# GAT layer on 8 cores: first load split and cut, mask order, gather buffer filled by VectorE, keys by pairs of quarters, product in its own bank

**Profile.** How to read it: one execution, slowest core, us unless ns; L and a number is a source line. 1 busy time by engine, 2 the same in 40 slices (tenths; PEclk the granted TensorE clock), 3 DMA queues, 4 the chain that set the end, 5 groups by cost and what they waited for, 6 DMA issues and landing times.

```text
span 175.8 us, 2302 instructions; the slowest of 8 cores (172.1 to 175.8 us)
## 1 busy us (share of the span) xinstructions
PE 113.5 (65%) x527; PEld 64.2 (37%) x528; DVE 107.1 (61%) x495; ACT 116.5 (66%) x175; POOL 99.8 (57%) x194
## 2 busy tenths in 40 slices
PE   0027753767977268268289699859687597498630
PEld 0011111144512033034155354527436387377420
DVE  0039979989881862788292689763789857207310
ACT  7045654899586199198848999999974334474520
POOL 8996003500526577878858777788743386862410
PEclk9999999999555558957957956999969858858985
DMA  4699999999999999999999999941000010101000
GB/s 125 190 291 338 316 360 337 335 349 339 345 322 316 362 337 307 321 339 309 314 345 347 319 323 315 351 164 44 11 0 2 13 34 18 37 14 29 16 17 26
DMA packets 7766, 38.14 MB, mean 217 GB/s; under 512 B 1650, under 2 KB 2846, under 8 KB 3524
## 3 DMA queue, kind: packets, MB, share of 16 engines
q1 hardware_dynamic: 6440, 35.81, 59.9%
q0 software_dynamic: 1248, 2.12, 5.5%
q10 hardware_dynamic: 60, 0.03, 0.1%
HBM read 37.82 MB, written 0.52 MB: 218 GB/s over the span
## 4 chain that ended last, share of the span: by engine, by line
DVE 27%; POOL 21%; PE 14%; ACT 12%; issue 11%; DMA 10%; SPq 1%; DVEq 0%; POOLq 0%; ACTq 0%
POOL work L616 11%; ACT mask_ring L691 5%; DMA work<-x,idx 5%; DVE V L845 5%; DMA a_sb<-a 5%; PE bank L1280 4%; POOL root L628 4%; ACT work L714 3%; DVE top L875 3%; PE bank L1293 2%; DVE cand L879 2%; DVE no_edge L1050 2%; PE bank L1270 2%; PE bank L1196 2%; PE bank L1299 1%
## 5 line engine op out<-in xcount | busy, mean ns | idle before, releaser
L691 ACT ACTIVATE mask_ring<-adj_ring,neg_half 127x2048 bf16<-127x2048 int32 (+1 forms) x33 | 65.1, 1994 | 15.8 <-DMA adj_ring<-adj 9.1
L1196 PE MATMUL bank<-mask_ring,pack_w 128*128 128x512 bf16 x128 | 48.1, 513 | 19.8 <-ACT mask_ring L691 13.7
L616 POOL DMA_INDIRECT work<-x,idx x39 | 40.8, 1046 | 16.1 <-issue 9.8
L1196 PEld LDWEIGHTS bank<-mask_ring,pack_w 128*128 128x128 bf16 x128 | 12.9, 120 | 43.3 <-ACT mask_ring L691 22.3
L714 ACT ACTIVATE work<-work,shift,root 128x128 f32<-128x128 f32 x39 | 16.4, 483 | 6.8 <-POOL shift L630 6.7
L1270 PE MATMUL bank<-xT,w_z 128*128 128x384 f32 (+2 forms) x26 | 15.5, 689 | 1.0 <-issue 1.0
L1280 PE MATMUL bank<-diag,work 127*128 127x127 f32 (+2 forms) x78 | 13.9, 323 | 3.5 <-POOL diag L657 2.5
L845 DVE MAX8 V<-bank 128x8 f32<-128x64 f32 (+2 forms) x72 | 15.1, 282 | 0.8 <-PE bank L1196 0.6
L1280 PEld LDWEIGHTS bank<-diag,work 127*128 127x128 f32 x78 | 12.9, 241 | 6.0 <-issue 4.2
L964 DVE BATCH_NORM_STATS2 bn<-work 128x6 f32<-128x128 f32 x39 | 8.7, 278 | 7.9 <-DMA work<-x,idx 7.9
L976 DVE TENSOR_SCALAR_CACHE_REDUCE work<-bank,s_own 128x384 f32<-128x384 f32 (+2 forms) x13 | 8.0, 613 | 8.6 <-PE bank L1271 8.6
(11 more groups left out here) (162 smaller groups left out, 221.8 us busy)
## 6 DMA issues: line engine op xcount, KB each, us to landing
adj_ring<-adj SPq DMA_DIRECT2D x32, 1024.0 KB, 23.5
adj_ring<-adj_heavy SPq DMA_DIRECT2D x1, 1024.0 KB, 6.4
work<-x,idx POOLq DMA_INDIRECT x39, 7.0
x_own<-x_rows SPq DMA_DIRECT2D x1, 576.0 KB, 16.3
out<-x_own SPq DMA_DIRECT2D x7, 63.5 KB
mask_ring<-cell_no ACTq DMA_DIRECT2D x7, 4.0 KB
w_sb<-w SPq DMA_DIRECT2D x1, 64.0 KB, 5.6
wT<-work SPq DMA_DIRECT2D x4, 1.5 KB
```

Of the source, the lines that this page charges most:

```text
L616: pool.indirect_dma_start(out=G[:, e, :], out_offset=None, in_=x[:, :], in_offset=bass.IndirectOffsetOnAxis(ap=idx[:, e:e + 1], axis=0), b ...
L691: nc.scalar.activation(mask_ring[rows, q % RING, :], adj_ring[rows, q % RING, :], ACT.Sign, bias=neg_half[rows, 0:1]).then_inc(act_mask, 1)
L1196: last = nc.tensor.matmul(bank, pack_w[:, c * (QC // CELLS) + k, :] if t else heavy_w[:, k, :], of_bank(mask_ring[:, q % RING, k * CELLS:( ...
```

**Starting point.**

| | us |
|---|---|
| median of 3 runs | 175.89 |
| lowest, highest | 175.69, 177.01 |
| the profiled execution's own time | 177.61 |
| its span on the slowest core (core 2) | 175.8 |
| spans of all eight cores | 172.1 to 175.8 |

**Task.**

```python
x, adj: (8192, 128) float32, (8192, 8192) int32     # adj is sparse, its first rows are the fullest
h = relu(layernorm(x, axis=-1))                     # eps 1e-5
u = h @ W                                           # W (128, 128)
e = leaky_relu((u @ a[:128])[:, None] + (u @ a[128:])[None, :], 0.2)
valid = (adj > 0) & (u.sum(axis=1) != 0)[None, :]
att = where(valid, softmax(where(valid, e, -1e9), axis=1), 0)
L, top = valid.sum(axis=1), att.max(axis=1)
A = where(att >= 1e-4, att, 0) * L[:, None]
A = where((top > 1e-4)[:, None], A, 0)
out = x + elu(u + A @ u)
```

**Change tried.**

- The first load of tile 0 comes as two DMAs, without the half of 96 partitions that is padding; VectorE writes -1 in that half of the mask, and ScalarE's mask of tile 0 becomes two instructions. The small loads of W and a come after the first light tile, and the stages that use them ("weights") after the first packs. The DMAs that write the last row of the mask ring come after ScalarE's first mask.
- GpSimd no longer fills the gather's buffer G with ramps (39 blocks); it makes one ramp and VectorE copies it into all. VectorE's constants move behind its keys 2.
- The quarters of a tile are laid out anew: quarters 0 and 1 give one bank of packed numbers, quarters 2 and 3 the other, so that one half's keys are taken after two quarters. Two banks hold packed numbers in place of three, and the free one holds the product with W, so "sums" no longer waits for the ELU before.
- The order tables are new: in ScalarE's the masks of tiles 7 and 8 stand ahead of more chunk work, in GpSimd's gathers 2 to 6 stand ahead of root 0, on VectorE "room" stands behind ranks 7 and 8, on TensorE lists 11 and 12 stand further forward.
- "stats" waits for each block of a gather by itself; "room" takes 6 instructions in place of 20; the flag is turned and counted before the last product.

```diff
+WIDE = sum(rows * spread for rows, spread in SPREADS if spread > min(spread for _, spread in SPREADS))
-HALVES = 3
+HALVES = 2
-VECTOR_ORDER = """keys 0, keys 1, decode 0, own 0, bounds 0, keys 2, keys 3, decode 1, rank 0, keys 4, keys 5, pick 0,
-                  decode 2, bounds 1, rank 1, pick 1, bounds 2, stats 0, keys 6, pick 2, rank 2, keys 7, pick 3, pick
-                  4, stats 1, pick 5, z 0, pick 6, stats 2, keys 8, keys 9, decode 3, stats 3, stats 4, bounds 3, z 1,
-                  max 0, z 2, inv 0, keep 0, rank 3, keys 10, keys 11, rank 4, stats 5, stats 6, pick 7, z 3, pick 8,
-                  z 4, max 1, keys 12, keys 13, decode 4, inv 1, keep 1, bounds 4, z 5, stats 7, rank 5, stats 8, pick
-                  9, elu 0, keys 14, keys 15, rank 6, z 6, max 2, pick 10, inv 2, z 7, max 3, keep 2, stats 9, inv 3,
...
+VECTOR_ORDER = """keys 0, keys 1, decode 0, keys 2, consts 0, own 0, keys 3, decode 1, bounds 0, rank 0, keys 4,
+                  bounds 1, rank 1, pick 0, keys 5, pick 1, decode 2, pick 2, keys 6, bounds 2, weights 0, stats 0,
+                  pick 3, keys 7, pick 4, stats 1, rank 2, weights 1, pick 5, keys 8, stats 2, pick 6, stats 3, keys
+                  9, decode 3, keys 10, bounds 3, stats 4, stats 5, rank 3, stats 6, z 0, pick 7, rank 4, keys 11,
+                  pick 8, z 1, max 0, keys 12, inv 0, keep 0, stats 7, z 2, keys 13, decode 4, stats 8, bounds 4, keys
+                  14, z 3, rank 5, rank 6, pick 9, z 4, pick 10, max 1, keys 15, z 5, inv 1, keep 1, z 6, max 2, stats
+                  9, keys 16, stats 10, keys 17, decode 5, z 7, bounds 5, inv 2, elu 0, keep 2, rank 7, rank 8, pick
+                  11, max 3, z 8, max 4, inv 3, pick 12, z 9, inv 4, max 5, keep 3, elu 1, keep 4, inv 5, stats 11,
+                  keep 5, room 0, elu 2, z 10, max 6, stats 12, inv 6, keep 6, elu 3, z 11, max 7, elu 4, inv 7, keep
+                  7, z 12, max 8, elu 5, inv 8, keep 8, elu 6, flags 0, count 0, elu 7, elu 8"""
-SCALAR_ORDER = """mask 0.0, mask 1.0, mask 1.1, mask 1.2, mask 1.3, mask 2.0, mask 2.1, own_norm 0, mask 2.2, mask
-                  2.3, own_T 0, mask 3.0, own_y 0, mask 3.1, mask 3.2, mask 3.3, not 1, mask 4.0, not 2, norm 0, mask
-                  4.1, turned 0, mask 4.2, mask 4.3, mask 5.0, norm 1, mask 5.1, turned 1, norm 2, mask 5.2, turned 2,
-                  mask 5.3, exp 0, norm 3, mask 6.0, turned 3, att 0, mask 6.1, att 1, norm 4, mask 6.2, turned 4,
-                  norm 5, mask 6.3, norm 6, turned 5, mask 7.0, turned 6, exp 1, not 3, sums 0, not 4, mask 7.1, mask
-                  7.2, mask 7.3, att 2, elu 0, norm 7, mask 8.0, mask 8.1, turned 7, att 3, mask 8.2, att 4, exp 2,
-                  mask 8.3, norm 8, exp 3, not 5, not 6, sums 1, norm 9, turned 8, elu 1, norm 10, turned 9, att 5,
...
+SCALAR_ORDER = """mask 0.0, cells 0, mask 1.0, mask 1.1, mask 1.2, mask 1.3, mask 2.0, mask 2.1, own_norm 0, mask 2.2,
+                  mask 2.3, mask 3.0, mask 3.1, not 1, mask 3.2, mask 3.3, mask 4.0, mask 4.1, not 2, mask 4.2, own_T
+                  0, mask 4.3, mask 5.0, own_y 0, mask 5.1, norm 0, mask 5.2, turned 0, norm 1, norm 2, mask 5.3, norm
+                  3, norm 4, mask 6.0, turned 1, not 3, mask 6.1, mask 6.2, turned 2, exp 0, mask 6.3, not 4, norm 5,
+                  mask 7.0, turned 3, mask 7.1, turned 4, norm 6, att 0, mask 7.2, norm 7, mask 7.3, turned 5, not 5,
+                  not 6, norm 8, exp 1, turned 6, att 1, mask 8.0, mask 8.1, mask 8.2, mask 8.3, att 2, turned 7, norm
+                  9, sums 0, att 3, norm 10, exp 2, turned 8, elu 0, att 4, turned 9, not 7, sums 1, not 8, exp 3, att
+                  5, exp 4, att 6, elu 1, turned 10, exp 5, sums 2, att 7, elu 2, att 8, sums 3, exp 6, norm 11, sums
...
-POOL_ORDER = """over 0, own 0, over 1, over 2, gather 0, gather 1, clamp 2, root 0, gather 2, gather 3, gather 4,
-                root 1, root 2, gather 5, over 3, gather 6, root 3, root 4, clamp 3, scale 0, clamp 4, root 5, root
-                6, gather 7, gather 8, over 4, scale 1, clamp 5, clamp 6, root 7, root 8, gather 9, finish 0, gather
...
+POOL_ORDER = """over 0, own 0, over 1, gather 0, gather 1, over 2, gather 2, clamp 2, gather 3, gather 4, gather 5,
+                gather 6, root 0, root 1, root 2, clamp 3, root 3, over 3, clamp 4, root 4, gather 7, gather 8, root
+                5, root 6, root 7, scale 0, over 4, root 8, clamp 5, clamp 6, gather 9, gather 10, scale 1, root 9,
...
-                  turn 9, z 8, turn 10, att 6, bounds 5, z 9, att 7, sums 2, lists 11, product 2, att 8, z 10, sums 3,
-                  lists 12, product 3, att 9, sums 4, product 4, sums 5, turn 11, product 5, att 10, z 11, turn 12,
-                  sums 6, z 12, product 6, att 11, sums 7, product 7, att 12, sums 8, product 8"""
+                  bounds 5, sums 1, lists 11, z 8, lists 12, att 5, z 9, att 6, product 1, turn 10, sums 2, att 7,
+                  product 2, z 10, att 8, sums 3, product 3, sums 4, att 9, turn 11, sums 5, z 11, product 4, turn 12,
+                  att 10, z 12, product 5, sums 6, att 11, product 6, sums 7, att 12, product 7, flag 0, sums 8,
+                  product 8"""
...
+        ramp = work[:, 2 * NLIST * P:2 * NLIST * P + D]
-        sought, xT_ps, z_ps, att_ps, summed = banks[HALVES:8]
+        sought, xT_ps, z_ps, att_ps, summed, product_ps = banks[HALVES:8]
         acc = summed[:, 0:P]
-        y_ps = summed[:, P:2 * P]
+        y_ps = product_ps[:, 0:P]
...
-            eng.wait_ge(adj_in[q % RING], 16 * (q // RING + 1))
+            eng.wait_ge(adj_in[q % RING], 16 * (q // RING + (2 if q % RING == 0 else 1)))
...
-            sp.dma_start(adj_ring[:, 0, :], adj_heavy).then_inc(adj_in[0], 16)
-            sp.dma_start(w_sb[:, :], w).then_inc(w_in, 16)
-            sp.dma_start(a_sb[:, 0:1], a[D:2 * D, :]).then_inc(w_in, 16)
-            sp.dma_start(a_sb[:, 2:3], a[0:D, :]).then_inc(w_in, 16)
+
+            sp.dma_start(adj_ring[WIDE:P, 0, :], adj_heavy[WIDE:P, :]).then_inc(adj_in[0], 16)
+            sp.dma_start(adj_ring[0:WIDE, 0, 0:CELLS], adj_heavy[0:WIDE, 0:CELLS]).then_inc(adj_in[0], 16)
...
+                    sp.dma_start(w_sb[:, :], w).then_inc(w_in, 16)
+                    sp.dma_start(a_sb[:, 0:1], a[D:2 * D, :]).then_inc(w_in, 16)
+                    sp.dma_start(a_sb[:, 2:3], a[0:D, :]).then_inc(w_in, 16)
...
+            pool.iota(ramp, pattern=[[1, D]], base=0, channel_multiplier=0, allow_small_or_imprecise_dtypes=True).then_inc(ramp_ready, 1)
...
-            o.then(pool.iota(G[:, :, :], pattern=[[0, NLIST], [1, D]], base=0, channel_multiplier=0, allow_small_or_imprecise_dtypes=True))
...
+                if j == 0:
+                    pool.wait_ge(G_filled, 1)
-                        bounds_check=last_node, oob_is_err=False).then_inc(gathered[j], 16)
+                        bounds_check=last_node, oob_is_err=False).then_inc(gathered[e], 16)
...
+            def cell_rows(_):
+
+                act.wait_ge(pack_ready, PACK_CONSTS)
+                for slot in range(1, RING):
+                    half, second = divmod((slot - 1) % QUARTERS, 2)
+                    numbers = cell_no[2:4, :] if second else cell_no[0:4, half * BANK:(half + 1) * BANK]
+                    last_row = mask_ring[SPARE:P, slot, :].rearrange("p (k c) -> p k c", k=numbers.shape[0])
+                    act.dma_start(last_row, numbers).then_inc(cells_in, 16)
+                    if slot == 1:
+                        act.wait_ge(row_filled, 5)
+                        act.dma_start(pack_w[SPARE:P, :, :], cell_row[:, :, :]).then_inc(cells_in, 16)
 
             def make_mask(t, c):
                 q = quarter_no(t, c)
                 wait_adj(act, q)
-                rows = slice(0, SPARE if t else P)
+                if t == 0:
+                    nc.scalar.activation(mask_ring[:, 0, 0:CELLS], adj_ring[:, 0, 0:CELLS], ACT.Sign, bias=neg_half[:, 0:1])
+                    act.wait_ge(bare_ready, 1)
+                    nc.scalar.activation(mask_ring[WIDE:P, 0, CELLS:], adj_ring[WIDE:P, 0, CELLS:], ACT.Sign,
+                                         bias=neg_half[WIDE:P, 0:1]).then_inc(act_mask, 1)
+                    return
+                rows = slice(0, SPARE)
                 nc.scalar.activation(mask_ring[rows, q % RING, :], adj_ring[rows, q % RING, :], ACT.Sign,
                                      bias=neg_half[rows, 0:1]).then_inc(act_mask, 1)
...
-                dve.wait_ge(packed_ready, quarter_no(t, QUARTERS - 1 if t else 0) + 1)
+                dve.wait_ge(packed_ready, quarter_no(t, 2 * bk + 1 if t else 0) + 1)
...
-                dve.wait_ge(gathered[j], 16 * count)
                 for e in range(e0, e0 + count):
+                    dve.wait_ge(gathered[e], 16)
                     o.then(nc.vector.bn_stats(bn[:, e, :], G[:, e, :]))
...
-                for n, tiles in enumerate(GROUPS):
-                    of = slice(tiles[0], tiles[-1] + 1)
```

(99 more changed lines are left out.)

108 lines of the change are left out of this document (43 added, 65 removed).

**After the run.** The kernel now needs 1.7% more time.

| | kernel before | kernel after |
|---|---|---|
| median of 4 runs, us | 176.45 | 179.49 |
| lowest, highest | 175.69, 177.14 | 179.02, 179.61 |
| span of the slowest core | 175.8 (core 2) | 177.7 (core 1) |
| spans of all cores | 172.1 to 175.8 | 170.3 to 177.7 |

The change makes the kernel slower: the ratio after/before is 1.0169, 95% interval 1.0112 to 1.0225. The slowest core is core 1 or 3 in all four runs of after; in the two profiled executions the median core went from 173.55 to 172.7 us. Executions in which the cores of one die ran at a lower granted clock and ended later are left out of every comparison with the kernel before.

A forecast was written before the change was run, and what follows sets the result against it. Bounds: the adjacency stream until about 115 us, then a 60 us chain through four engines, none full. Sum: masks 4, stream 1, "room" and product's bank 2, lists 1 to 2; 175.9 less 8 is about 168 us, range 162.5 to 174.5.

The forecast's parts named there:

- The first gather 3 us earlier: Start of the kernel: taking out both early waits counted for 3 us, though VectorE's new fill of G costs some microseconds.
- the two waits that the forecast counted at the start: Before the first keys at 17.62 us: 8.25 us for the small load of a, 3.62 us for constants on VectorE.
- Gathers 2 to 6 ahead of root 0 bring the middle up to 8 us earlier: Middle, GpSimd: gather 2, at 60.90 us before, could start from about 52; no gain by itself, as the stream still ends near 114.
- The stream ends about 1 us earlier: Adjacency stream, ending near 114 us: 0.4 MB less to load, counted as 1 us in the sum.
- The last mask starts near 117 us: End of the stream: early masks bring the last mask from 121.37 to about 117 us, 4 us in the sum.
- The last pick (the last node numbers handed to the gathers) at 133 to 138 us: Behind the masks: decode, bounds and ranks without "room" between, and lists moved forward, bring its end from 147.10 to 133 to 138.
- moved lists: Behind the masks: lists 11 and 12 moved forward, 1 to 2 us in the sum.
- the shorter "room": Behind the masks: "room", counted together with the product's own bank, 2 us in the sum.
- From the last pick to the end, 28.7 us plus some of the chunk work that was put off: Tail: 28.7 us before; delayed chunk work adds some 5 us each on ScalarE and TensorE, so only part of 10 comes through.
- The rival, TensorE's queue as the limit behind the masks, with 178 us: After 117 us: work behind the masks and only two packed-number banks make TensorE's queue the limit; slower by over 1%: 0.06.

**Why the prediction was wrong: the last pick came nearly as early as forecast, and the end did not follow.**

The forecast was 168 us, 8 less than before; the kernel took 179.49 against 176.45. Its steps, one by one:

- **The first gather 3 us earlier: right in kind, 2.1 us in size.** It starts at 43.4 us instead of 45.5 on the slowest core, 0.6 to 3.0 us earlier over the eight. Of the two waits that the forecast counted at the start, the 8.25 us are a transfer; the 3.62 us are VectorE's own work on constants, which the change moved behind the keys. The keys of tile 0 start 4.9 us earlier (12.69 instead of 17.62). VectorE's copy of the gather's buffer takes 5.35 us, but it ends at 9.68, and VectorE still waited 1.9 us for TensorE before the keys.
- **Gathers 2 to 6 ahead of root 0 bring the middle up to 8 us earlier: right for the gathers, wrong for what follows them.** The sixth block is gathered from 50.6 us on instead of 60.9 (slowest cores), but the first root, on which the work on gathered rows depends, comes at 72.8 us instead of 59.3 (69.4 on core 0). The forecast also read the old gap too long: GpSimd was not free from about 52 us, as the last two of the five blocks had to wait for their node numbers until 53.3 and ended at 55.6.
- **The stream ends about 1 us earlier: some 3 us on the slowest core. The last mask starts near 117 us, worth 4 us in the forecast's sum: missed on most cores.** It starts at 116.7 and 117.4 us on two cores, at 118.5 to 120.6 on five and at 123.1 on the slowest (core 1), against 119.0 to 121.4 before. The median core gained 0.7 us of the 4, and the slowest lost 1.7.
- **The last pick (the last node numbers handed to the gathers) at 133 to 138 us: right on six cores of eight, in part by luck.** It was 133.7 to 136.4 us on six, 138.5 and 141.1 on the others, against 143.0 to 146.9 before. Most of the gain did not come from the masks: from the start of the last mask to the end of the last pick it took 17.0 to 18.5 us instead of 24.1 to 25.9. The forecast had left 16 to 21 us for it, and as it came out near the short end, it made up for the masks that came later than forecast. What moved lists, the shorter "room" and the new order each gave there no run separated.
- **From the last pick to the end, 28.7 us plus some of the chunk work that was put off: this is the step that failed.** It was 36.1 to 36.9 us on the eight cores (135.9 to 172.0 us on core 0, 133.9 to 170.3 on core 4), against 28.3 to 29.4 before. The forecast charged this stretch with work of ScalarE and TensorE, and it put the queue of the output stores at nothing, without looking at it. With that queue made quick, by stores of 128 rows, the stretch took 30.6 to 32.9 us: 28.7 plus a few, as forecast.
- **The rival, TensorE's queue as the limit behind the masks, with 178 us: near in time by luck, wrong in cause.** TensorE was busy 105.0 us instead of 113.5, and from 165 to 177 us it was busy for 2.55 of 12 us.

**The main cause: the stores of the eight light tiles pile up behind one another, each of 127 rows on a single DMA engine.** A store of 127 rows runs on one of the core's 16 DMA engines: while stores are outstanding, the DMA share is 0.07, at 21 to 22 GB/s. That makes 2.95 us for each; the one of 118 rows takes about 1.5, so the eight need 22.2 us. In the kernel before, the first of them left at 132.6 to 134.9 us and the last at 170.5 on the slowest core, and the last three were 3.67 us apart, so each found the queue nearly empty. The change did two things. It put the first store behind the small "sums" transfers of tiles 4, 5 and 6 in SyncE's table, and the last step on its rows behind gather 12, root 11 and scale 5 in GpSimd's, so that it left at 145.7 to 153.0 us. And the rows behind it came faster, the last three 2.2 us apart where nothing held them up. On the slowest core all eight stores were issued within 18.9 us, which is less than they need. From the first on the end was fixed: seven of the eight cores end 24.6 or 24.7 us behind it, and the eighth 25.5. The same pile holds back the small transfer from which the flag is made (the flag says whether any row needs the slow path): 5.7 us from issue to landing instead of 2.3. As TensorE has the flag ahead of tile 8's last products, it stands still for 4.1 us there, and the last rows come late.

Four things show it:

- With every store widened to 128 rows and nothing else touched, the transfers take 0.45 of the DMA engines at 126 to 130 GB/s for well under a microsecond each, the kernel takes 174.43 us instead of 179.49, and the small transfer is read 1.7 us after its issue. So the pile costs the new kernel 5.1 us. Without it the change is a gain of 1.5% (0.9 to 2.1%).
- The same widening in the kernel before changes nothing: ratio 0.999 (0.9949 to 1.0032). The slow stores were there, but had slack.
- With the flag turned last, the last rows were done at 166.6 us on the slowest core, and the core still ended at 177.0, 24.6 us behind its first light store. Taking out the computation's wait alone gave 178.97 us.
- With only the first two light stores moved forward, the kernel took 178.63 us: the other six were issued within 13.3 us, need 16.3, and piled up anew. From the last pick to the end it took 34.2 to 34.9 us, some 2 less than in the changed kernel and some 2 more than with wide stores. So the early place of the first store alone is not enough.

The Trainium skill, "DMA: Bandwidth & Descriptors", section "Why a DMA increments its semaphore by 16 and not by 1", says that the number of engines of a DMA is the largest up to 16 that divides the slowest dimension (of those greater than one) of both its patterns: all 16 for 128 partitions, one for 127. By that rule the stores of 127 rows in both kernels use one engine and the one of 118 rows two. The trace agrees (a DMA share of 0.07 with 127 rows, 0.14 from 165.0 to 166.5 us where the store of 118 rows runs, bursts of 0.45 averaged over a half microsecond or more with 128).

**What holds the rest, 174.4 us instead of 168.** With the wide stores seven cores end between 166.8 and 171.4 us, and only one at 173.2. Its last pick comes at 142.6 us, where the forecast had 133 to 138; on the others it comes at 134.0 to 138.5. On that core ScalarE waits 8.0 us near 60 us for results of TensorE, and takes them up 6.6 us after the products end on record. In the changed kernel the slowest core, core 1, shows the same: ScalarE waits 8.51 us, and the last of the products it waits for ends at 61.56 us, 7.4 us before it starts. In the four executions of the changed kernel the slowest core ended 3.5 to 5.0 us behind the median core, in the profiled one of the kernel before 2.3. Waits view of that core, 55 to 75 us (engine, line and operation, released by: us in all, times, longest), then the records:

```profile
ACT work L732 <- remote: 8.5, 1, 8.5
...
DVE chosen L980 <- remote: 5.5, 2, 3.6
```

```profile
59.43 2.13 PE L1254 MATMUL bank<-ident,xn_own 128*128 128x128 f32 x9
...
68.92 1.26 ACT L732 ACTIVATE work<-bank 128x384 f32<-128x384 f32 x3 [8.51 <-remote]
```

On core 4 of the same execution ScalarE takes them up at 61.43 us, and that core starts its last mask 6.4 us earlier (116.7 against 123.1) and ends 7.4 us earlier (170.3 against 177.7). In all eight traces of the changed kernel and its variants that have a wait of over 4 us at this line, the slowest core is one that has it. That this late release costs the slowest core the difference is argued from these traces; no run takes it out alone. With the order of GpSimd's early gathers put back, the waits were 2.5 us at most in one trace, yet the kernel was no faster (179.93 us); with wide stores besides it took 174.42, where it was 174.43 without, and its trace has a wait of 9.8 us on the slowest core. So the order of the gathers is not shown to bring the waits about, and nothing here settles what does.

**What to carry to other kernels.**

Before reordering work, work out for every queue when its first and last transfer can leave and how long they take one behind the other; here eight stores that need 22.2 us were issued over 36 us before the change and over 19 us after it, the queue became the end of the kernel, and no engine's row shows it. Work that gets faster at the end presses on the queue behind it just as a late first transfer does. When every core ends the same time behind one event (24.6 us behind the first store here), look for a queue that drains, and check it by making the computed result earlier: here the rows then came 3 to 5 us earlier and the end stayed. The constant distance alone shows little, as the cores also ended a constant 36.1 to 36.9 us behind their last pick. See also what share of the DMA engines a transfer takes: one row more took these stores from a share of 0.07 to bursts of 0.45, and cost the kernel before nothing.

**What the runs showed of the hardware.**

- A store of 127 rows of 512 B moved at 21 to 22 GB/s with a DMA share of 0.07, one of 128 rows in bursts of 126 to 130 GB/s with a share of 0.45.
- A store of 118 rows of 512 B had a share of 0.14, at 40 GB/s.
- Behind such stores, the issue of a small DMA of 1.5 KB on SyncE takes longer as well: 2.35 and 3.28 us for the last two in the changed kernel, 0.68 us for the same two with stores of 128 rows.
- In the changed kernel ScalarE took up results of TensorE 7.4 us after their records end, on core 1, at 61.6 to 68.9 us and a granted clock of 0.50, after a wait of 8.5 us; with wide stores 6.6 us, on core 7. In the kernel before, the longest such wait was 3.2 us, of VectorE on core 5.
- Widening a store from 127 to 128 rows shortened what follows the last rows by half a microsecond at most: each core ended 5.3 to 5.6 us behind them in the kernel before, 5.4 to 5.9 in the changed one and 4.9 to 5.5 in the changed one with wide stores.
- TensorE stood still from 163.3 to 167.7 us, at a granted clock of 1.00 throughout; half a microsecond after it took up work again the clock fell to 0.50, from 2.4 to 1.2 GHz. Windows of the changed kernel, core 1 (columns as in a page's windows: length, busy us of PE, PEld, DVE, ACT, POOL, granted clock, DMA share, GB/s):

```profile
163.50:167.50 4.00, 0.00 (x0) 0.00 (x0) 0.33 (x3) 0.59 (x3) 0.00 (x0) 1.00 0.10 29
167.50:169.00 1.50, 1.33 (x8) 1.33 (x9) 0.80 (x4) 0.00 (x0) 0.23 (x1) 0.73 0.07 22
169.00:170.00 1.00, 0.63 (x4) 0.34 (x3) 0.00 (x0) 0.28 (x1) 0.23 (x1) 0.50 0.07 22
```

So behind the wait for the flag's transfer tile 8's last products ran at the lower clock. The six matmuls of its weighted sum took 1.36 us, and the two of the product with W 0.79, where with wide stores they took 0.83 and 0.49 at a clock of 1.00: some 0.8 us together.
